# A four-layer graph kernel on 8 cores: the third layer's weight blocks are made by turning the standard deviations instead of the weights

## The chip, the cores and the metric

One Trainium2 chip, all 8 cores, the same program on each. The batch of 128 graphs is split by graphs, 16 to a core, and no core talks to another. The metric is the device time of the slowest core in microseconds (us). Each core has five engines that run their own instruction streams in order and meet through semaphores: PE (TensorE, matrix products), DVE (VectorE), ACT (ScalarE), POOL (GpSimd), and SP (SyncE), which issues transfers here.

## What is computed

Four layers, each followed by a residual and a layer norm. The change touches the third (L2 in the code). For every graph, with `x` of 64 nodes by 128 features and `adj` of 64 by 64:

```python
hi = einsum('bsh,hk->bsk', x, W1[:H]);  hj = einsum('bsh,hk->bsk', x, W1[H:])
h = relu(hi[:, :, None, :] + hj[:, None, :, :] + b1)
y = _layernorm(einsum('bijk,kl->bijl', h, W2) + b2, gamma, beta)   # rsqrt(var + 1e-5)
out = einsum('bij,bijh->bih', adj, y)
x = _layernorm(x + out)
```

Each pair (i, j) thus needs one number, 1/std of its row of 128 features; `adj[i, j] / std[i, j]` is the weight with which the pair's row enters node i's sum. The first layer has the same form of sum with plain `adj` as weights, the second is an attention over the neighbours, and the fourth one matrix product with `adj`.

## The kernel before, in words

A core holds its 16 graphs as 8 units of two graphs (NU = 8), in two groups of four units (NG = 2, GU = 4). All work stays in SBUF and PSUM; only small transfers run after the start.

**Variances (tiles 0 to 31, some 224 to 398 us).** The third layer goes over the pairs twice. The first pass only finds the variances. There are 32 tiles of 2048 pairs, 16 to a group (TILES = 16). A tile's path: DVE adds the two projections into one of four slots of `pairs` (`l2_form`, L1044); odd tiles are rectified by ACT (`l2_relu`, L1062), even ones (from 2 on) by DVE itself (`l2_clip_dve`, L1050); PE multiplies by the centred W2 in two halves (`l2_product`, L1079) into `wide[0]` and `wide[1]`; ACT squares each half (`l2_square`, L1086); PE sums the squares over features (`l2_mean`, L1098) into `scores[g]`, a PSUM bank of 128 rows by 512 columns, of whose rows 64 hold pairs.

The orders are written out by hand. PE per tile T: product(T, 0), mean(T-1), product(T, 1), then extras. ACT per tile T: square(T, 0), relu(T+2) where T+2 is odd, extras, square(T, 1). DVE runs ahead of PE by up to four slots: form(T) waits until product(T-4, 1) has read its slot.

Waits that matter: product(T, h) waits for square(T-1, h), mean(T) for square(T, 1), relu(T+2) for form(T+2).

**Weights, once per group.** When a group's 16 means are in, five steps make its weights. (1) ACT takes the square root of the whole bank into `std_rows` (`l2_std`, L1106). (2) DVE inverts it in four pieces of 128 columns (`l2_invert`, L1115). (3) POOL multiplies by `adj_rows` into `weights` (`l2_weigh`, L1121). (4) PE turns `weights` by four 128x128 transposes (`turn_weights`, L970). (5) ACT copies the result into `w_blocks` in two strided copies (`copy_blocks`, L980). `w_blocks` has the layout of `adj_blocks`: 128 partitions (parity and neighbour j) by 4 units of 128 columns in pairs, of which one column is zero. Its readers are the sum of weights (`l2_sum_pe`, L1128, and `l2_sum_act`), the windows of the second pass (`near_window`, L551) and the gather (`near_gather`, L476).

For group 0 these steps lie within the tiles of group 1. ACT's root stands in tile 17, DVE's four pieces stand after form (and clip) 20, 21, 22 and 23, PE's turn after product(22, 1), ACT's copies in tile 22, PE's sum after product(23, 1).

**Second pass (steps s = 16 to 23, one unit each, some 382 to 472 us).** Per step and k = 0 to 3, PE spreads one projection over a PSUM tile (`near_spread`, L412), DVE takes the maximum with the other into `pairs` (`near_form`, L608), PE sums with the windows (`near_weigh`, L459). Spreads take turns in PSUM banks, so a spread waits for the form that read its bank; the order on PE around the change is

```
s=16, k=3: spread(17,0,0), weigh(16,1)
s=17, k=0: weigh(16,2), spread(17,0,1)
s=17, k=1: spread(17,1,0), weigh(16,3), spread(17,1,1), project(19)
```

Group 1's steps lie here. The root follows mean(31); DVE's four pieces stand after the forms of (16,3) (two), (17,0) and (17,1); POOL's multiply stands behind `near_pool(16)`, and so before `near_pool(17)`, which selects the sums of step 16; PE's turn is behind (17,3); ACT's copies come in step 17, before window(20); the sum of weights is behind PE's (18,1). POOL per step: the base of the result two steps back (`near_base`, L686, L690), the selection of the step before (`near_select`, L643, L646), the join (L671), and the split of a later projection into three parts (`near_split`, L631 to L637), which SP then spreads out by small transfers (L734).

The functions that the change touches:

## Time and profile before

| what | value |
|---|---|
| time, median of 3 runs | 491.17 us (488.83 to 492.24) |
| the profiled execution's own time | 489.58 us |
| its span on the slowest core (core 2) | 487.7 us |
| spans of the other cores | 481.3 to 484.1 us |
| mean granted PE clock, core 2 and core 7 | 0.968 and 0.986 |
| busy on core 2: PE, DVE, ACT, POOL | 432.1, 393.3, 250.8, 220.1 us |

The profile is one execution on its slowest core. Times within it count from the start of the span. "Idle before" is the time in which the engine stood still ahead of an instruction, with what ended it. An fp32 product is shown as two instructions, so a tile half (two products) is "x4" and a mean (four) is "x8". The granted clock of PE is 1.00 at 2.4 GHz and 0.50 at 1.2 GHz. The time between the span and the execution's own time, 1.9 us, lies outside the program's instructions.

### The profile page before, as it was taken

What the parts mean: (1) busy time and instruction counts of PE and PEld (TensorE: products, weight loads), DVE (VectorE), ACT (ScalarE), POOL (GpSimd) and SP (SyncE); (2) the same over time, 40 slices, a digit from 0 to 9 for tenths busy, and PEclk for the clock granted to TensorE, in tenths of its full rate; (3) what the DMA queues carried; (4) which work ended last, traced back from release to release, by engine and by line L of the source; (5) the groups of instructions that cost most, each with busy time, mean ns of one, the idle gap of its engine ahead of it and who ended that gap; (6) DMA issues with size and microseconds to landing.
All of it is one profiled execution on the core that took longest, in us unless ns stands there. A gap on an engine that the chain in (4) does not pass through costs nothing.

```text
span 487.7 us, 7142 instructions; the slowest of 8 cores (481.3 to 487.7 us)
## 1 busy us (share of the span) xinstructions
PE 432.1 (89%) x2578; PEld 158.1 (32%) x2578; DVE 393.3 (81%) x404; ACT 250.8 (51%) x458; POOL 220.1 (45%) x312
## 2 busy tenths in 40 slices
PE   3787999999988799689899989999999998998882
PEld 2223333323322242133233423333343322432342
DVE  5799998998998889769889372778555379999886
ACT  3124335556534357567586577766767542453323
POOL 1343889878772677947002000001004015699451
PEclk9999999999999979879899999999999999999995
DMA  3730000000000000000000000000000000000001
GB/s 99 211 112 9 10 15 12 9 18 9 13 14 1 0 1 2 0 1 1 0 0 1 0 0 2 0 0 2 0 1 8 8 5 10 13 9 15 4 0 44
DMA packets 12490, 8.06 MB, mean 17 GB/s; under 512 B 10272, under 2 KB 11296, under 8 KB 12456
## 3 DMA queue, kind: packets, MB, share of 16 engines
q1 hardware_dynamic: 11672, 6.20, 4.9%
q0 software_dynamic: 352, 1.08, 0.7%
q8 instruction: 21, 0.34, 0.3%
q10 hardware_dynamic: 432, 0.33, 0.3%
q14 instruction: 13, 0.11, 0.1%
HBM read 4.72 MB, written 0.52 MB: 11 GB/s over the span
## 4 chain that ended last, share of the span: by engine, by line
PE 52%; DVE 27%; issue 9%; ACT 5%; POOL 4%; DMA 2%; DVEq 0%; ACTq 0%; POOLq 0%
PE wide L1079 21%; DVE pairs L608 20%; PE sums_b L459 6%; PE wide L412 4%; PE side L1098 3%; PE sums_b L1098 3%; POOL pool_tile L876 3%; PE side L893 2%; PE sums_b L893 2%; PE misc L376 2%; ACT pool_tile L1086 2%; DVE pairs L1044 1%; DMA rows<-in_row_pack 1%; DVE pairs L864 1%; PE misc L374 1%
## 5 line engine op out<-in xcount | busy, mean ns | idle before, releaser
L608 DVE TENSOR_TENSOR pairs<-wide,c_neg 128x1024 f32<-128x1024 f32 x141 | 165.6, 1214 | 13.0 <-PE wide L412 12.0
L1079 PE MATMUL wide<-pairs,w 128*128 128x512 f32 x256 | 122.6, 613 | 2.3 <-ACT pool_tile L1086 2.3
L1044 DVE TENSOR_TENSOR pairs<-p,q 128x2048 f32<-128x2048 f32 (+1 forms) x33 | 76.2, 2324 | 37.4 <-PE wide L1079 26.4
L459 PE MATMUL sums_b<-pairs,windows 128*32 128x512 f32 x768 | 102.3, 606 | 0.9 <-DVE pairs L608 0.7
L1086 ACT ACTIVATE pool_tile<-wide,cols 128x1024 f32<-128x1024 f32 x64 | 70.9, 1114 | 39.4 <-PE wide L1079 38.8
L412 PE MATMUL wide<-spread,sel 64*128 64x512 bf16 x296 | 56.2, 392 | 21.5 <-DVE pairs L608 16.4
L1079 PEld LDWEIGHTS wide<-pairs,w 128*128 128x128 f32 x256 | 45.2, 190 | 71.0 <-issue 65.9
L608 DVE TENSOR_TENSOR pairs<-side,c_neg 128x1024 f32<-128x1024 f32 x40 | 48.7, 1217 | 15.4 <-PE side L412 15.4
L559 ACT ACTIVATE r_sb<-sums_b,block_of 128x128 f32<-128x128 f32 x92 | 26.2, 368 | 54.6 <-PE sums_b L459 54.6
L876 POOL TENSOR_TENSOR pool_tile<-p,q 128x2048 f32<-128x2048 f32 x11 | 39.7, 3623 | 11.7 <-PE sums_b L893 6.6
L864 DVE TENSOR_TENSOR pairs<-p,wide 128x2048 f32<-128x2048 f32 x19 | 42.3, 2278 | 1.0 <-ACT wide L834 1.0
L412 PEld LDWEIGHTS wide<-spread,sel 64*128 64x128 bf16 x296 | 13.7, 93 | 84.4 <-DVE pairs L608 55.5
L1121 POOL TENSOR_TENSOR weights<-inv_rows,adj_rows 128x512 f32<-128x512 f32 x2 | 2.6, 1284 | 84.2 <-DVE inv_rows L1115 84.2
L631 POOL TENSOR_TENSOR a_full<-a_sb,rows 128x128 f32<-128x128 f32 x23 | 14.4, 625 | 55.3 <-ACT a_sb L533 55.2
L566 ACT COPY rt_sb<-misc 128x128 f32<-128x128 f32 x24 | 6.4, 266 | 60.4 <-PE misc L476 60.4
L643 POOL TENSOR_TENSOR r_half<-r_sb 128x256 f32<-128x256 f32 x23 | 16.9, 733 | 41.0 <-issue 28.9
L1062 ACT ACTIVATE pairs<-pairs 128x2048 f32<-128x2048 f32 x16 | 30.4, 1902 | 2.5 <-DVE pairs L1044 2.5
L434 POOL TENSOR_TENSOR pool_tile<-pool_tile,c_pos 128x1024 f32<-128x1024 f32 x11 | 26.0, 2368 | 10.0 <-ACT pool_tile L424 9.9
L459 PEld LDWEIGHTS sums_b<-pairs,windows 128*32 128x32 f32 x768 | 15.3, 108 | 28.9 <-issue 24.9
L881 ACT ACTIVATE pool_tile<-pool_tile 128x2048 f32<-128x2048 f32 x11 | 21.0, 1907 | 3.3 <-POOL pool_tile L876 3.2
L686 POOL TENSOR_SCALAR f_sums<-rows,node 128x128 f32<-128x128 f32 x32 | 19.1, 603 | 0.6
L1098 PE MATMUL side<-pool_tile,window_mean 128*32 128x512 f32 x128 | 17.3, 614 | 2.1 <-ACT pool_tile L1086 2.0
(199 smaller groups left out, 568.2 us busy)
## 6 DMA issues: line engine op xcount, KB each, us to landing
spread<-parts SPq DMA_DIRECT2D x142, 16.0 KB
w<-in_mats SPq DMA_DIRECT2D x1, 768.0 KB, 10.2
rows<-in_row_pack SPq DMA_DIRECT2D x1, 640.0 KB, 8.2
adj_rows<-in_adj_rows_d POOLq DMA_DIRECT2D x1, 512.0 KB, 4.2
adj_loops<-in_adj_diag POOLq DMA_DIRECT2D x1, 512.0 KB, 5.4
x<-in_x_nodes SPq DMA_DIRECT2D x1, 512.0 KB, 9.4
x_t<-in_x_feats SPq DMA_DIRECT2D x1, 384.0 KB, 7.5
adj_blocks<-in_adj_cross SPq DMA_DIRECT2D x1, 320.0 KB, 5.5
```

Source lines behind the costliest of these rows:

```text
L412: m = nc.tensor.matmul(near_bank(n)[:, h * CH:(h + 1) * CH], sel[of_half, b, :], spread[of_half, s % 2, k * CH:(k + 1) * CH], start=True, ...
L434: nc.gpsimd.tensor_tensor(at, at, c_pos[:, s % 4].unsqueeze(2).to_broadcast([P, 2, 4, D]), ALU.add) \
L459: m = nc.tensor.matmul(near_sums[32 * q:32 * q + 32, :], windows[:, s % 4, q, 32 * k:32 * k + 32], pairs[:, pairs_slot(s, k), at * CH:(at ...
L559: m = nc.scalar.activation(r_sb[:, e, :], near_sums[:, e * D:(e + 1) * D], ACT.Copy, scale=block_of[:, e:e + 1])
L608: nc.vector.tensor_tensor(pairs[:, pairs_slot(s, k), b * 2 * CH:(b + 1) * 2 * CH].rearrange("p (h i d) -> p h i d", h=2, d=D), near_bank(n ...
L864: nc.vector.tensor_tensor(tile_out(forms[:, form_slot("l1", g, n), :]), a, c, ALU.max).then_inc(l1["formed"], 1)
L876: nc.gpsimd.tensor_tensor(tile_out(pool_tile[:, m % 2, :]), a, c, ALU.subtract).then_inc(l1["pooled"], 1)
L1044: nc.vector.tensor_tensor(out_of[:, rows_of], a[:, rows_of], c[:, rows_of], ALU.add) \
L1062: nc.scalar.activation(slot, slot, ACT.Relu).then_inc(l2["relued"], 1)
L1079: m = nc.tensor.matmul(wide[h][:, c * CH:(c + 1) * CH], w[:, W2C, :], forms[:, form_slot("l2", tile), (2 * h + c) * CH:(2 * h + c + 1) * C ...
L1086: nc.scalar.activation(squares[:, tile % 2, h, :], wide[h][:, :], ACT.Square, bias=cols[:, C_B2C:C_B2C + 1]) \
L1098: m = nc.tensor.matmul(scores[g][32 * q:32 * q + 32, :], window_mean[:, 31 - t:63 - t], squares[:, tile % 2, q // 2, (q % 2) * CH:(q % 2 + ...
```

## The change

The square roots are turned, not the weights. PE transposes `std_rows` (four 128x128 transposes, `l2_turn`) into `misc` (group 0) or `proj` (group 1). DVE inverts straight out of that bank, only the columns that hold pairs: two pieces of 128 columns in place of four (`inv_cols`). POOL then multiplies `adj_blocks` by the inverses, each used for both columns of its pair, and writes `w_blocks` itself. ACT's copies and the tile `inv_rows` are gone; the readers of `w_blocks` wait for POOL's multiply.

The places move too. Group 0: PE's turn from tile 22 to tile 19, DVE's two pieces after forms 20 and 21. Group 1: PE's turn from behind (17,3) to behind (16,3), DVE's pieces after the forms of (17,0) and (17,1), POOL's multiply from ahead of `near_pool(17)` to behind it, and window(20) from ACT's step 17 to the start of its step 18's inputs.

```diff
@@ -545,7 +545,7 @@
             if s in (0, 3):
                 act.wait_ge(loaded["blocks" if s else "blocks_first"], 16)
             if l2b(s):
-                act.wait_ge(l2["blocks_out"], 2 * ((s % NU) // GU) + 2)
+                act.wait_ge(l2["weighed"], (s % NU) // GU + 1)
             after(act, near["weighted"], 4 * (s - 3))
             dst = windows[:, s % 4].rearrange("p q (k c) -> p q k c", k=4)[:, :, :, 0:8]
             nc.scalar.copy(dst, near_blocks(s).rearrange("p (q k m) -> p q k m", q=4, k=4)) \
@@ -1102,28 +1102,41 @@
         def l2_std(act, g):
             act.wait_ge(l2["scored"], TILES * (g + 1))
-            after(act, l2["inverted"], 4 * g)
+            after(act, l2["turned"], g)
             nc.scalar.activation(std_rows[:, :], scores[g][:, :], ACT.Sqrt, bias=cols[:, C_EPS:C_EPS + 1]) \
                 .then_inc(l2["std_out"], 1)
-        def l2_invert(v, g, piece):
+        def l2_turn(pe, g, bank):
+
+            pe.wait_ge(l2["std_out"], g + 1)
+            for i4 in range(4):
+                m = nc.tensor.transpose(bank[:, i4 * P:(i4 + 1) * P], std_rows[:, i4 * P:(i4 + 1) * P], ident[:, :])
+            m.then_inc(l2["turned"], 1)
+
+        def l2_invert(v, g, piece, bank):
             if piece == 0:
-                v.wait_ge(l2["std_out"], g + 1)
+                v.wait_ge(l2["turned"], g + 1)
                 after(v, l2["weighed"], g)
-            at = slice(piece * P, piece * P + P)
-            nc.vector.reciprocal(inv_rows[:, at], std_rows[:, at]).then_inc(l2["inverted"], 1)
+            half = TILES // 2
+            src = bank[:, :].rearrange("p (i q t) -> p t q i", i=4, q=4)[:, piece * half:(piece + 1) * half]
+            dst = inv_cols[:, piece * P:(piece + 1) * P].rearrange("p (t q i) -> p t q i", q=4, i=4)
+            nc.vector.reciprocal(dst, src).then_inc(l2["inverted"], 1)
         def l2_weigh(g_eng, g):
-            g_eng.wait_ge(l2["inverted"], 4 * (g + 1))
-            g_eng.wait_ge(l1["turned"], NG)
-            after(g_eng, l2["turned"], g)
-            nc.gpsimd.tensor_tensor(weights[:, :], inv_rows[:, :], adj_rows[:, g, :], ALU.mult) \
+            g_eng.wait_ge(l2["inverted"], 2 * (g + 1))
+            g_eng.wait_ge(l1["o_filled"], g + 1)
+
+            def both(t):
+                return t[:, group(g), :].rearrange("p u (x r) -> p (u x) r", r=2)
+
+            nc.gpsimd.tensor_tensor(both(w_blocks), both(adj_blocks),
+                                    inv_cols[:, :].unsqueeze(2).to_broadcast([P, 2 * P, 2]), ALU.mult) \
                 .then_inc(l2["weighed"], 1)
         def l2_sum_pe(pe, g, bank):
-            pe.wait_ge(l2["blocks_out"], 2 * g + 2)
+            pe.wait_ge(l2["weighed"], g + 1)
             for n, u in enumerate(units(g)):
                 m = nc.tensor.matmul(bank[:, n:n + 1], w_blocks[:, u, :], ones[:, :], start=True, stop=True)
             m.then_inc(l2["summed"], 1)
@@ -1310,7 +1323,7 @@
                 near_split(g_eng, s)
             for s in range(NEAR_L0, NEAR):
                 near_pool(g_eng, s)
-                if s == NEAR_L0:
+                if s == NEAR_L0 + 1:
                     l2_weigh(g_eng, 1)
                 if s == NEAR - 2:
                     l3_stage_pool(g_eng, 0)
@@ -1389,17 +1402,14 @@
                     norm_var(v, 1, 1)
                 if tile == 12:
                     norm_rstd(v, 1, 1)
-                if TILES + 4 <= tile < TILES + 8:
-                    l2_invert(v, 0, tile - TILES - 4)
+                if TILES + 4 <= tile < TILES + 6:
+                    l2_invert(v, 0, tile - TILES - 4, misc)
             for s in range(NEAR_L0, NEAR):
                 for k in range(4):
                     for b in range(2):
                         near_form(s, k, b, v)
-                    if (s, k) == (NEAR_L0, 3):
-                        l2_invert(v, 1, 0)
-                        l2_invert(v, 1, 1)
                     if s == NEAR_L0 + 1 and k < 2:
-                        l2_invert(v, 1, 2 + k)
+                        l2_invert(v, 1, k, proj)
                     if k == 2 and s - 2 >= NEAR_L0:
                         near_stats(v, s - 2)
                     if (s, k) == (NEAR_L0 + GU + 1, 3):
@@ -1526,8 +1536,6 @@
                     l2_lin_act(act, 1, tile - 11)
                 if tile == TILES + 1:
                     l2_std(act, 0)
-                if tile == TILES + 6:
-                    copy_blocks(act, l2, 0, misc)
                 if tile == TILES + 8:
                     l2_sum_act(act, 0, misc)
                 if tile == TILES + 7:
@@ -1559,9 +1567,9 @@
                 near_act_out(act, s)
                 if s == NEAR_L0 + 1:
                     near_copy_ac(act, s + 2)
-                    copy_blocks(act, l2, 1, proj)
-                    near_window(act, s + 3)
                 else:
+                    if s == NEAR_L0 + 2:
+                        near_window(act, s + 2)
                     near_act_in(act, s)
                 if s == NEAR_L0 + 2:
                     l2_sum_act(act, 1, proj)
@@ -1659,8 +1667,8 @@
                     l2_lin_pe(pe, 1, tile - 11)
                 if tile >= NG * TILES - 3:
                     near_spread(pe, NEAR_L0, 8 * NEAR_L0 + 2 * (tile - NG * TILES + 3) + 1)
-                if tile == TILES + 6:
-                    turn_weights(pe, l2, 0, misc)
+                if tile == TILES + 3:
+                    l2_turn(pe, 0, misc)
                 if tile == TILES + 7:
                     l2_sum_pe(pe, 0, misc)
                 if tile == TILES + 8:
@@ -1671,9 +1679,9 @@
             for s in range(NEAR_L0, NEAR):
                 for k in range(4):
                     near_pe(pe, s, k)
-                    if (s, k) == (NEAR_L0 + 1, 3):
+                    if (s, k) == (NEAR_L0, 3):
                         pe.wait_ge(near["maxed"], maxed_through(NEAR_L0, 2))
-                        turn_weights(pe, l2, 1, proj)
+                        l2_turn(pe, 1, proj)
                     if (s, k) == (NEAR_L0 + 2, 1):
                         l2_sum_pe(pe, 1, proj)
                     if (s, k) == (NEAR - 2, 3):
```

## Rows read from the trace of the kernel before

**Rows 1.** The page, busy time of each engine over the span.

```profile
PE 432.1 (89%) x2578; PEld 158.1 (32%) x2578; DVE 393.3 (81%) x404; ACT 250.8 (51%) x458; POOL 220.1 (45%) x312
```

**Rows 2.** Stretches: us, busy us (xinstructions) of PE, PEld, DVE, ACT, POOL, PEclk, DMA share, GB/s.

```profile
320.00:340.00 20.00, 20.00 (x69) 7.05 (x68) 15.93 (x11) 13.89 (x12) 1.29 (x1) 1.00 0.00 1
...
400.00:420.00 20.00, 17.95 (x136) 6.64 (x134) 19.26 (x20) 5.99 (x22) 11.26 (x23) 1.00 0.05 11
```

**Rows 3.** Chain that ended last, 336 to 349 us: start us, us, what.

```profile
336.13 1.00 PE sums_b L1098 x8
...
348.30 0.45 PE misc L970 x4
```

**Rows 4.** Timeline of DVE, 320 to 329 us: start us, us, what [idle before].

```profile
320.54 2.29 DVE L1044 TENSOR_TENSOR pairs<-p,q 128x2048 f32<-128x2048 f32 x1 [1.89 <-PE wide L1079]
322.87 1.23 DVE L1050 TENSOR_SCALAR pairs<-pairs 128x2048 f32<-128x2048 f32 x1
325.78 0.95 DVE L1115 RECIPROCAL inv_rows<-std_rows 128x128 f32<-128x128 f32 x1 [1.68 <-ACT std_rows L1106]
326.65 2.23 DVE L1044 TENSOR_TENSOR pairs<-p,q 128x2048 f32<-128x2048 f32 x1
```

**Rows 5.** Timeline of PE, 332 to 352 us.

```profile
332.43 3.70 PE L1079 MATMUL wide<-pairs,w 128*128 128x512 f32 x8
336.06 1.07 PE L1098 MATMUL sums_b<-pool_tile,window_mean 128*32 128x512 f32 x8
...
346.31 1.98 PE L1079 MATMUL wide<-pairs,w 128*128 128x512 f32 x4
348.13 0.60 PE L970 MATMUL misc<-ident,weights 128*128 128x128 f32 x4
...
350.76 1.06 PE L1098 MATMUL sums_b<-pool_tile,window_mean 128*32 128x512 f32 x8 [0.31 <-ACT pool_tile L1086]
```

**Rows 6.** Timeline of ACT, 325 to 336 us, and its copies at 348.77.

```profile
325.07 0.68 ACT L1106 ACTIVATE std_rows<-side,cols 128x512 f32<-128x512 f32 x1
...
332.55 1.90 ACT L1062 ACTIVATE pairs<-pairs 128x2048 f32<-128x2048 f32 x1
334.45 1.11 ACT L1086 ACTIVATE pool_tile<-wide,cols 128x1024 f32<-128x1024 f32 x1
...
348.77 0.80 ACT L980 COPY w_blocks<-misc 64x256 f32<-64x256 f32 x2 [2.23 <-PE misc L970]
```

**Rows 7.** Timeline of PE after two pauses, 200 to 239 us.

```profile
200.81 1.93 PE L893 MATMUL sums_b<-pool_tile,window_a 128*32 128x512 f32 x8 [2.85 <-ACT pool_tile L881]
...
234.07 3.31 PE L1079 MATMUL wide<-pairs,w 128*128 128x512 f32 x4 [2.29 <-ACT pool_tile L1086]
237.31 1.35 PE L1098 MATMUL side<-pool_tile,window_mean 128*32 128x512 f32 x8
```

**Rows 8.** The stretch after the second pause (columns of rows 2).

```profile
234.00:236.00 2.00, 1.93 (x3) 0.97 (x4) 1.97 (x2) 0.93 (x1) 0.00 (x0) 0.63 0.00 0
```

**Rows 9.** Timeline of PE on core 7, the first of these pauses.

```profile
199.30 1.06 PE L893 MATMUL sums_b<-pool_tile,window_a 128*32 128x512 f32 x8 [2.84 <-ACT pool_tile L881]
```

**Rows 10.** Chain that ended last, 401 to 414 us.

```profile
401.92 0.34 PE wide L412 x2
...
413.18 0.39 PE wide L412 x2
```

**Rows 11.** Timeline of DVE, 399 to 404 us.

```profile
399.33 1.75 DVE L1115 RECIPROCAL inv_rows<-std_rows 128x128 f32<-128x128 f32 x2
401.00 2.51 DVE L608 TENSOR_TENSOR pairs<-wide,c_neg 128x1024 f32<-128x1024 f32 x2
```

**Rows 12.** Timeline of POOL, 407 to 417 us.

```profile
407.52 1.28 POOL L1121 TENSOR_TENSOR weights<-inv_rows,adj_rows 128x512 f32<-128x512 f32 x1 [6.43 <-DVE inv_rows L1115]
...
415.91 0.73 POOL L643 TENSOR_TENSOR r_half<-r_sb 128x256 f32<-128x256 f32 x1 [1.42 <-issue]
```

**Rows 13.** POOL's other 512-element multiply, by its line: ns min/median/max.

```profile
L963 POOL TENSOR_TENSOR weights<-score_c,row_inv x2: 1042/2010/2979, 206.4 to 257.0; 128x512 f32<-128x512 f32 x2
```

More of the change, by code:

```diff
@@ L269, in program @@
         std_rows = sb("std_rows", [P, CH])
-        inv_rows = sb("inv_rows", [P, CH])
+        inv_cols = sb("inv_cols", [P, 2 * P])
         n_full = sb("n_full", [P, NU, 2, D])
@@ L312, in program @@
         l2 = sems("l2", "staged lin_filled lin_out formed clipped relued y_filled squared scored std_out inverted weighed "
-                        "turned blocks_out summed sum_out")
+                        "turned summed sum_out")
         l3 = sems("l3", "staged xs_in gathered gathered_out o_filled o_sum x_new y_dve y_act")
```

## The prediction, made before the changed kernel was run

> **What bounds the kernel now.** I read the page first, then the table of stretches, then the chain that ended last, and last the timelines of single engines around the two places where the change works. The page shows PE as the busiest engine [rows 1], but the change works in two stages with different limits. Around 320 to 340 us, where group 0's weights are made, PE is busy 20.00 of 20 us at full clock, while DVE and ACT have idle time [rows 2]. The chain runs through PE there, and the four transposes of the old weights are a piece of it [rows 3]. So in this stage DVE time saved is worth nothing, and any pause of PE is paid in full. Around 400 to 420 us, group 1's place, DVE is busy 19.26 of 20 us and PE 17.95 [rows 2]; there the chain goes back and forth between the two [rows 10].
>
> **Group 0: what goes.** Two of four reciprocals leave DVE, which waits for PE anyway there: nothing. ACT's two copies took 0.80 us at 348.77 [rows 6], after ACT had waited for the turn. They made square(22, 1) late, and mean(22) on PE started after 0.31 us of idle time [rows 5]. This 0.31 us goes. PE's turn of 0.45 us [rows 3] is only moved, from tile 22 to tile 19: nothing by itself.
>
> **Group 0: what the new place of the turn does.** Here I see the main effect. DVE runs ahead of PE. The four reciprocals of before stand behind forms 20 to 23, so the form ahead of the first one is form 20: it started at 320.54, when PE had read slot 16, and the first reciprocal followed at 325.78, as soon as ACT's root (325.07, 0.68 us) allowed it [rows 4, 6]. That root was tile 17's extra. Now the first reciprocal waits for PE's turn, which stands in PE's order behind product(19, 1). The turn of before stands behind product(22, 1), so the mean after it, at 350.76, is mean(22); three tiles earlier, 336.06 is mean(19), and the block at 332.43 is product(19, 1) and product(20, 0) [rows 5]. Behind the waiting reciprocal in DVE's queue stands form 21; relu 21 needs that; and relu 21 stands in ACT's order ahead of square(19, 1), for which mean(19) waits. So PE's next work after product(20, 0) hangs on DVE's wait for PE itself. Step by step:
> - product(19, 1) takes 1.82 us (346.31 to 348.13 for the same half), so the turn starts at 332.43 + 1.82 = 334.25 and its last transpose ends 0.60 later, at 334.85 [rows 5].
> - The waiting engine started 0.04 us after such an end (ACT at 348.77 after 348.73) [rows 5, 6]: the reciprocal starts at 334.89. From a reciprocal's start to the next form 0.87 us [rows 4]: form 21 starts at 335.76, and with 2.29 us ends at 338.05.
> - relu 21 starts at about 338.09, square(19, 1) 1.90 us later (332.55 to 334.45) at 339.99, and with 1.11 us it ends at 341.10 [rows 6]. With 0.05 us to PE, mean(19) starts at 341.15 in place of 336.06: 5.09 us late. PE has the turn and product(20, 0) done by about 336.6, so some 4.5 us are a pause.
> - From mean(19) to mean(22) before: 350.76 - 336.06 = 14.70 us, of which 0.45 was the turn and 0.31 ACT's lateness, so 13.94 without them [rows 3, 5]. After: 341.15 + 13.94 = 355.09, or **+4.3 us** at mean(22).
> The four slots refill during the pause, PE then goes on at its own pace to the second pass, and no idle time of PE lies on the way in which 4.3 us could be won back (the table of stretches has PE at 20 of 20) [rows 2]. The bounds: the reciprocal from PSUM with a stride is not in the trace. If its 128 elements took a plain form's time for 2048 (2.29), the pause would grow by 1.4; if they took the share of a form of 128 elements, it would shrink by 0.7 [rows 4]. I take the SBUF reciprocal's 0.87, since the element count is the same.
>
> **The clock after the pause.** In this trace PE fell to half clock after pauses of this kind. After 2.85 us eight instructions took 1.93 us, where the same took 1.06 on core 7; after 2.29 us four took 3.31 in place of 1.98, and the next eight 1.35 in place of 1.07 [rows 5, 7, 9]. The granted clock reads 0.63 there [rows 8]. The second case cost 1.33 + 0.28 = 1.6 us. On core 7 the first pause, 2.84 us long, cost nothing [rows 9], so the bounds of this term are 0 and, for a fall twice as long, 3.2. I take **+1.6 us**: core 2, which sets the time, paid it, and this pause is longer than both.
> The Trainium skill (TensorE: Matmul & The Clock Gate, section "HAM oscillation — how this bites in real kernels") describes the loop in which matrix work outruns its supply, the array falls to half rate during the wait, and the next group starts cold, at half the throttled time as the price. By it the price would be due on all cores; by core 7's row alone it would be nothing, and the whole sum below 1.6 us smaller. The trace bears the rule out on core 2, and the pause on core 7 shows that it needn't come each time.
>
> **Group 1.** Two reciprocals (399.33 to 401.00) leave DVE ahead of form (17,0,0) [rows 11]. But DVE's next form, (17,0,1), waited for PE's spread in the chain (401.92 + 0.34 = 402.26) [rows 10], while DVE itself was free at about 402.14. So DVE, freed 0.9 us sooner (its next spread comes only at about 400.1), only waits longer. And PE's turn now stands between weigh(16, 1) and weigh(16, 2), ahead of that very spread: its 0.45 us [rows 3] makes it 402.71. From there DVE goes on as before, with the two reciprocals that stay. The turn's old place behind (17,3) doesn't give the time back: the chain shows the spread at 413.18 waiting for DVE [rows 10], so PE had a little slack there. I put this at **+0.4 us**. Bounds: -1.74 (two reciprocals of 0.87, if PE were not late) and +0.45.
>
> **POOL.** Its multiply took 1.28 us [rows 12]. The new one has as many elements but an operand that is repeated in twos, which the trace doesn't show; the nearest row, with an operand repeated along 64, took 1.04 and 2.98 us [rows 13]. I take 2 us. In group 1 it starts at about 408 (DVE's second reciprocal ends there), and the next thing that matters behind it is the selection at 415.91, which had 1.42 us of idle time ahead of it and follows some 1.9 us of base work; even 5 us would be hidden. If that cover were gone, each further us would delay PE's sum of weights by as much. The selection of step 16 no longer waits for the weights, but its taker on PE comes in PE's order after work that DVE paces: nothing. ACT's copies and window(20) lie beside idle ACT time: nothing. In group 0, PE's sum of weights is four tiles away: nothing.
>
> **Sum.** 489.58 (the profiled execution) + 4.3 + 1.6 + 0.4 = 495.9 us. The median of the runs before is 1.6 above this execution, which I count half, since the median is of three runs only: **496.7 us**, or 1.1% above the median.
>
> **Rivals.**
> - *No stall* (0.13). DVE's wait is covered, as it would be if forms 21 and 22 were already in their slots: then only -0.3 and +0.4 remain, 489.7 us. For it: DVE has four slots of lead and idle time. Against: form 21 stands behind the wait by the order of the program.
> - *Faster* (0.05). Group 1's stretch is really paced by DVE, and the two reciprocals come off it: 489.58 - 1.74 - 0.31 = 487.5 us. It decides if spread (17,0,1) is out before 401.3, where DVE would be free for it, and group 0's wait costs nothing. For it: DVE 19.26 of 20 us [rows 2]. Against: the chain through PE at 401.92 [rows 10]. It alone is under 1%.
> - *A second slow stretch* (0.12). The clock stays low twice as long (1.6 more), or POOL's repeated operand costs so much that the sum of weights waits: from 497.5 to 500 us.
> - *My forecast* (0.70): 494 to 498.5 us.
>
> **How the numbers follow.** A measurement of this kernel tells about 1%, 4.9 us, from no change. My forecast's 6.3 us passes that unless the clock holds (4.7 us), which I give a fifth of its 0.70: 0.14 within 1%, 0.56 beyond. With the first rival (0.13) and most of the second (0.04) within, and the third (0.12) beyond, less 0.02 that I leave for what I don't see on the fast side (with the last 0.01 of the second): slower 0.66, same 0.31, faster 0.03. The range 490.0 to 500.0 us takes in the upper half of the first rival and most of the third.
>
> **What would show it.** Right: a pause of PE of 4 to 5 us ahead of one mean, some 9 us after the root of group 0, ended by ACT's square; a DVE idle time of some 10 us ahead of the first reciprocal, released by PE; granted clock 0.5 just after; two reciprocals per group; mean(22) about 4.3 us later against ACT's root of group 0, or nearer 6 with the clock; form (17,0,1) released by PE with more idle time before it. Wrong: PE at 20 of 20 us through that stage, or PE waiting for POOL's multiply at the sum of weights.

## The result

The changed kernel is slower: 494.69 us in the median against 489.32, a ratio of 1.0117 with a 95% interval of 1.0086 to 1.0149, so 4.2 to 7.3 us on the median before. The forecast had 496.7 us. Its profiled execution took 494.21 us, the span of its slowest core (core 3 here, core 2 before) is 492.3 us. Busy time tells nothing of it: PE has the same 432 us of work as in [rows 1], DVE 3.2 us less.

```profile
PE 432.3 (88%) x2578; PEld 157.7 (32%) x2578; DVE 390.1 (79%) x400; ACT 249.2 (51%) x454; POOL 220.7 (45%) x312
```

**Group 0.** Where the time went is seen in three timelines of the same ten microseconds. DVE's (start us, us, what, idle before) has the clip of tile 20, and then nothing until PE's turn, against 1.68 us of waiting for ACT's root in [rows 4]:

```profile
321.20 1.23 DVE L1050 TENSOR_SCALAR pairs<-pairs 128x2048 f32<-128x2048 f32 x1
333.22 0.96 DVE L1124 RECIPROCAL inv_cols<-misc 128x128 f32<-128x128 f32 x1 [10.79 <-PE misc L1113]
334.09 2.23 DVE L1044 TENSOR_TENSOR pairs<-p,q 128x2048 f32<-128x2048 f32 x1
...
337.10 2.23 DVE L1044 TENSOR_TENSOR pairs<-p,q 128x2048 f32<-128x2048 f32 x1
339.36 2.07 DVE L1050 TENSOR_SCALAR pairs<-pairs 128x2048 f32<-128x2048 f32 x1
```

ACT's has the root, and the rectifying of form 21 only after that form:

```profile
323.40 0.68 ACT L1106 ACTIVATE std_rows<-side,cols 128x512 f32<-128x512 f32 x1
...
336.36 1.91 ACT L1062 ACTIVATE pairs<-pairs 128x2048 f32<-128x2048 f32 x1 [5.37 <-DVE pairs L1044]
338.17 2.10 ACT L1086 ACTIVATE pool_tile<-wide,cols 128x1024 f32<-128x1024 f32 x2
```

PE's has the turn (now L1113) behind product(19, 1), then product(20, 0), and a pause of 4.42 us ahead of mean(19), where PE had none in [rows 5]:

```profile
332.58 0.60 PE L1113 MATMUL misc<-ident,std_rows 128*128 128x128 f32 x4
333.02 1.88 PE L1079 MATMUL wide<-pairs,w 128*128 128x512 f32 x4
339.32 1.59 PE L1098 MATMUL sums_b<-pool_tile,window_mean 128*32 128x512 f32 x8 [4.42 <-ACT pool_tile L1086]
340.84 4.82 PE L1079 MATMUL wide<-pairs,w 128*128 128x512 f32 x8
...
354.85 1.06 PE L1098 MATMUL sums_b<-pool_tile,window_mean 128*32 128x512 f32 x8
```

The chain of waits walks the same circle, PE, DVE, ACT, PE, with the turn as its start:

```profile
332.74 0.45 PE misc L1113 x4
...
333.22 0.96 DVE inv_cols L1124
334.18 2.16 DVE pairs L1044
...
338.17 1.10 ACT pool_tile L1086
...
339.32 1.59 PE sums_b L1098 x8
```

Counted from ACT's root of group 0, mean(19) starts 339.32 - 323.40 = 15.92 us later, against 336.06 - 325.07 = 10.99 before [rows 5, 6]: 4.93 us late (5.09 were forecast). The products behind the pause take 4.82 us where [rows 5] has 3.70, and the granted clock (the last but two of the columns) shows why:

```profile
338.00:340.00 2.00, 0.68 (x8) 0.16 (x8) 1.97 (x2) 2.00 (x3) 2.00 (x1) 0.93 0.00 0
340.00:342.00 2.00, 2.00 (x10) 0.64 (x3) 2.00 (x2) 0.27 (x1) 0.34 (x1) 0.50 0.00 0
342.00:344.00 2.00, 2.00 (x5) 0.91 (x4) 1.64 (x2) 0.01 (x1) 0.00 (x0) 0.72 0.00 0
344.00:346.00 2.00, 2.00 (x8) 0.54 (x10) 2.00 (x1) 1.40 (x2) 0.00 (x0) 1.00 0.00 0
```

By these rows PE lost (0.07 + 0.50 + 0.28) x 2 = 1.7 us of its clock. Mean(22) starts 354.85 - 323.40 = 31.45 us behind the root against 350.76 - 325.07 = 25.69: **+5.8 us**, where 4.3 + 1.6 were forecast. All cores show it. From the root of group 0 to that of group 1 it was 72.8 us on each of the eight before, and is 78.6 to 79.5 us now: 78.6 on cores 1, 3 and 6, and 79.1 to 79.5 on the five others. These two sets differ in the clock: between 330 and 350 us it was granted at 0.91 on the three, at 0.83 on the five.

**Group 1.** ACT's root of group 1 is the zero for this stage. In the timeline of the kernel before it is

```profile
397.90 0.69 ACT L1106 ACTIVATE std_rows<-sums_b,cols 128x512 f32<-128x512 f32 x1 [1.42 <-PE sums_b L1098]
```

and in that of the changed kernel

```profile
401.98 0.69 ACT L1106 ACTIVATE std_rows<-sums_b,cols 128x512 f32<-128x512 f32 x1 [1.42 <-PE sums_b L1098]
```

In the changed kernel's timelines PE's turn stands ahead of the sum weigh(16, 2), behind which the spread of (17,0,1) comes, and DVE waits 1.68 us for that spread. PE's timeline, then DVE's:

```profile
405.08 0.66 PE L1113 MATMUL side<-ident,std_rows 128*128 128x128 f32 x4
405.67 1.06 PE L459 MATMUL sums_b<-pairs,windows 128*32 128x512 f32 x8
```

DVE's rows are the forms (17,0,0), (17,0,1) and (18,2,0):

```profile
404.20 1.22 DVE L608 TENSOR_TENSOR pairs<-wide,c_neg 128x1024 f32<-128x1024 f32 x1 [0.69 <-PE wide L412]
407.10 1.22 DVE L608 TENSOR_TENSOR pairs<-wide,c_neg 128x1024 f32<-128x1024 f32 x1 [1.68 <-PE wide L412]
...
421.86 2.54 DVE L608 TENSOR_TENSOR pairs<-wide,c_neg 128x1024 f32<-128x1024 f32 x2 [0.61 <-PE wide L412]
```

Form (17,0,1) starts 407.10 - 401.98 = 5.12 us behind the root, against 402.3 - 397.9 = 4.4 before [rows 10]. Form (18,2,0) starts at 19.88 us against 19.23 in the kernel before, by its row

```profile
417.13 2.54 DVE L608 TENSOR_TENSOR pairs<-wide,c_neg 128x1024 f32<-128x1024 f32 x2 [0.42 <-PE wide L412]
```

and the first residual sum of the fourth layer at 78.8 against 78.1: **+0.65 us**, the forecast's term being 0.4.

**POOL.** Its multiply (now L1133) took two quite different times:

```profile
337.26 3.08 POOL L1133 TENSOR_TENSOR w_blocks<-adj_blocks,inv_cols 128x512 f32<-128x512 f32 x1 [78.97 <-DVE inv_cols L1124]
...
412.99 1.16 POOL L1133 TENSOR_TENSOR w_blocks<-adj_blocks,inv_cols 128x512 f32<-128x512 f32 x1
```

### The profile page after: what moved, and what is told of

It reads as the page before. It is cut to its first block, busy times and chain, and to the rows that moved or that the text cites. A ratio compares the mean times of both kernels' runs of the same rounds, so it can differ in the third digit from the quotient of the medians.

```text
span 492.3 us, 7134 instructions; the slowest of 8 cores (488.6 to 492.3 us)
## 1 busy us (share of the span) xinstructions
PE 432.3 (88%) x2578; PEld 157.7 (32%) x2578; DVE 390.1 (79%) x400; ACT 249.2 (51%) x454; POOL 220.7 (45%) x312
## 4 chain that ended last, share of the span: by engine, by line
PE 51%; DVE 29%; issue 9%; ACT 5%; POOL 4%; DMA 2%; DVEq 0%; ACTq 0%; POOLq 0%
DVE pairs L608 21%; PE wide L1079 20%; PE sums_b L459 6%; PE wide L412 4%; PE sums_b L1098 3%; PE side L1098 3%; DVE pairs L864 2%; POOL pool_tile L876 2%; PE side L893 2%; DVE pairs L1044 2%; PE misc L376 2%; ACT pool_tile L1086 2%; DMA rows<-in_row_pack 1%; PE misc L374 1%; PE side L796 1%
## 5 line engine op out<-in xcount | busy, mean ns | idle before, releaser
L459 PE MATMUL sums_b<-pairs,windows 128*32 128x512 f32 x768 | 104.0, 614 | 0.9 <-DVE pairs L608 0.7
L1133 POOL TENSOR_TENSOR w_blocks<-adj_blocks,inv_cols 128x512 f32<-128x512 f32 x2 | 4.2, 2120 | 79.0 <-DVE inv_cols L1124 79.0
L1098 PE MATMUL sums_b<-pool_tile,window_mean 128*32 128x512 f32 x128 | 17.6, 622 | 4.6 <-ACT pool_tile L1086 4.4
L1050 DVE TENSOR_SCALAR pairs<-pairs 128x2048 f32<-128x2048 f32 x15 | 19.2, 1283 | 0.5
```

What stands on the lines that cost most here:

```text
L459: m = nc.tensor.matmul(near_sums[32 * q:32 * q + 32, :], windows[:, s % 4, q, 32 * k:32 * k + 32], pairs[:, pairs_slot(s, k), at * CH:(at ...
L1098: m = nc.tensor.matmul(scores[g][32 * q:32 * q + 32, :], window_mean[:, 31 - t:63 - t], squares[:, tile % 2, q // 2, (q % 2) * CH:(q % 2 + ...
```

## The experiments

The time of a run goes by its slowest core, and that one varies by some us with the clock it was granted long before the change's place: in the kernel before, the root of group 0 comes at 318.7 us on core 7 (mean granted clock 0.986) and at 325.1 on core 2 (0.968). So beside the times I use distances within the profile: from ACT's root of group 0 to its root of group 1 ("root to root"), and from the latter to form (18,2,0). Each is the same on all eight cores to 0.03 us, but for root to root in the changed kernel. The rows below are of each run's slowest core.

| run | root to root, us | root 1 to form (18,2,0), us | ratio to before, 95% interval |
|---|---|---|---|
| before | 72.83 | 19.23 | 1 |
| changed | 78.6 to 79.5 | 19.88 | 1.0117 [1.0086, 1.0149] |
| turn in tile 18 | 72.45 | 19.88 | 1.0032 [1.0000, 1.0064] |
| relu behind the square | 74.98 | | 1.0051 [1.0017, 1.0085] |
| inverts behind 23, 24 | 72.45 | | 1.0019 [0.9984, 1.0054] |
| pause filled, nine | 80.17 | | 1.0181 [1.0114, 1.0247] |
| pause filled, four | 76.93 | | one execution |
| before, two reciprocals fewer | 72.83 | 19.23 | one execution |
| turn behind (17,1) | 72.45 | 19.15 | 0.9971 [0.9939, 1.0004] |
| early spread | 72.45 | 18.35 | 0.9947 [0.9918, 0.9976] |
| both | 72.45 | 18.59 | 0.9965 [0.9934, 0.9995] |

The theory: group 0's new place of the turn holds up DVE, and by the orders of the queues PE itself; group 1's new place stands in front of the spread on which DVE waits. The main rival: the new operations cost the time themselves, the reciprocals out of PSUM or POOL's strided write.

**1. The turn one tile earlier.**

```diff
-                if tile == TILES + 3:
+                if tile == TILES + 2:
                     l2_turn(pe, 0, misc)
```

> The changed kernel with PE's turn of group 0 one tile earlier (behind product(18, 1)); all else as changed. Theory (the pause comes from the order: DVE's first reciprocal waits for PE's turn, form 21 stands behind it): the turn ends some 4.6 us earlier, the pause of 4.4 us and the half clock behind it go; from ACT's root of group 0 to that of group 1 it is 72 to 73 us in place of 78.6, and the time falls by 5 to 6 us, to between the kernel before less 0.5 us and the kernel before plus 1 us. Rival (the reciprocals out of PSUM, or POOL writing the blocks, cost the time wherever the turn stands): root to root stays near 78 us and the time 5 us above the kernel before.

PE's timeline has no pause left: mean(18) and mean(19), behind the turn, follow their products without idle time.

```profile
328.38 0.60 PE L1113 MATMUL misc<-ident,std_rows 128*128 128x128 f32 x4
...
330.63 1.06 PE L1098 MATMUL sums_b<-pool_tile,window_mean 128*32 128x512 f32 x8
...
335.25 1.07 PE L1098 MATMUL sums_b<-pool_tile,window_mean 128*32 128x512 f32 x8
```

DVE still waits for the turn, but where it has time:

```profile
329.01 0.96 DVE L1124 RECIPROCAL inv_cols<-misc 128x128 f32<-128x128 f32 x1 [6.17 <-PE misc L1113]
```

Root to root is 72.45 us, 0.38 less than before, which is what ACT's copies had cost (0.31 was forecast, their idle time alone). The same instructions, one tile apart: +6 us or nothing. The rival falls. The time is 1.6 us above the kernel before by the ratio, where I expected 1 at most; the interval, 0 to 3.1 us, holds that, and group 1's part (below) is still in it.

**2. The other end of the same wait.** The turn stays in tile 19; DVE's two pieces go behind forms 23 and 24.

```diff
-                if TILES + 4 <= tile < TILES + 6:
-                    l2_invert(v, 0, tile - TILES - 4, misc)
+                if TILES + 7 <= tile < TILES + 9:
+                    l2_invert(v, 0, tile - TILES - 7, misc)
```

> The changed kernel with DVE's two reciprocals of group 0 behind forms 23 and 24 in place of 20 and 21; the turn stays in tile 19. Theory: form 23 waits for product(19, 1) anyway, so the turn is done when the first reciprocal comes; no wait of DVE for the turn over 0.3 us, no pause of PE, root to root 72 to 73 us, time within 1 us of the kernel before. Rival (the reading of PSUM or the write by POOL costs the time): root to root stays over 76 us.

Again 72.45 us, and DVE's timeline shows the reciprocal straight behind form 23, without a wait:

```profile
334.70 2.29 DVE L1044 TENSOR_TENSOR pairs<-p,q 128x2048 f32<-128x2048 f32 x1 [1.07 <-PE wide L1079]
336.92 0.95 DVE L1124 RECIPROCAL inv_cols<-misc 128x128 f32<-128x128 f32 x1
```

So it is the distance between turn and reciprocal in the two queues that counts, not the place of either.

**3. ACT's order.** In tile 19 alone the rectifying of form 21 goes behind square(19, 1).

```diff
-                if relu_next and tile >= 4:
+                if relu_next and tile >= 4 and tile != TILES + 3:
                     l2_relu(act, tile + 2)
...
-                if relu_next and tile < 4:
+                if relu_next and (tile < 4 or tile == TILES + 3):
                     l2_relu(act, tile + 2)
```

> The changed kernel with one swap on ACT: in tile 19 the rectifying of form 21 stands behind square(19, 1) and not ahead of it. Theory (mean(19) waits only because ACT's order puts relu 21 ahead of its square): mean(19) starts on time, PE's only pause is one of 0.5 to 1.5 us ahead of product(21, 0), the clock holds, root to root 73.5 to 74.5 us, the time 4 to 5.5 us under the changed kernel. Rival (PE needs form 21 itself, by whatever order): the pause moves to product(21, 0) with some 4 us, and root to root stays at 77 us or more.

PE's timeline of this run, with mean(19), product(21, 0) and mean(21):

```profile
335.08 1.06 PE L1098 MATMUL sums_b<-pool_tile,window_mean 128*32 128x512 f32 x8
...
339.66 1.96 PE L1079 MATMUL wide<-pairs,w 128*128 128x512 f32 x4 [1.60 <-ACT pool_tile L1086]
...
346.87 1.06 PE L1098 MATMUL sums_b<-pool_tile,window_mean 128*32 128x512 f32 x8 [0.63 <-ACT pool_tile L1086]
```

Mean(19) is on time, 335.08 - 323.65 = 11.43 us behind the root (10.99 and the turn's 0.45), and the pause is 1.60 us ahead of product(21, 0). So most of the 4.4 us came by ACT's order, as the forecast had it. The 1.60 us that are left end with a square too, square(20, 0), which in ACT's order still comes behind the rectifying of form 21. Root to root, 74.98, is above the 74.5 that I expected, and the time, 3.7 us under the changed kernel's median, short of the 4. A second pause of 0.63 us comes ahead of mean(21). By the timelines it follows from the clip of tile 22, which took 2.06 us (below, under what was not expected); form 23, its rectifying and the square stand behind it. No run shows that pause without the long clip.

**4. The clock's share.** Work without use is put into the pause: products into a bank that is free then.

```diff
+                if tile == TILES + 4:
+                    pe.wait_ge(l2["lin_out"], 3 * NG)
+                    for _ in range(9):
+                        nc.tensor.matmul(proj, w[:, W2C, :], p2[:, 0, :], start=True, stop=True)
                 if tile > 0:
                     l2_mean(pe, tile - 1)
```

> The changed kernel with nine idle products (128x512, results thrown away) on PE between product(20, 0) and mean(19), 4.1 us of work inside the pause of 4.4 us. Theory (the pause costs twice: 4.3 us of waiting and 1.6 us of half clock after it): the granted clock stays 1.00, mean(19) starts at the same distance from the root of group 0 as in the changed kernel, and root to root falls by 1.3 to 2 us, to 76.8 to 77.5 us; time 1 to 2 us under the changed kernel. Rival (the clock loss costs nothing, since ACT or DVE sets the pace while the slots refill): root to root stays within 0.5 us of 78.6.

This one missed: I had taken 0.45 us for a product, which is what one of its two instructions takes. The nine took 7.8 us and made mean(19) late by 3.2 us more; root to root rose to 80.17 us, and the median of four executions was 497.1 us. The run told only that PE then went on at full clock. With four:

> As the run with nine idle products, but four of them: nine took 7.8 us and overfilled the pause; four should take 3.5 us. Theory: the clock stays 1.00, mean(19) starts 15.9 us behind the root of group 0 as in the changed kernel, root to root 76.8 to 77.1 us (78.6 to 79.5 in the changed one), so the half clock costs 1.6 to 2.5 us. Rival (the clock loss is free): 78 us or more.

PE's timeline of that run, with the four products (L1657), mean(19) and the products behind it:

```profile
334.93 3.60 PE L1657 MATMUL side<-p,w 128*128 128x512 f32 x8
339.52 1.06 PE L1098 MATMUL sums_b<-pool_tile,window_mean 128*32 128x512 f32 x8 [0.99 <-ACT pool_tile L1086]
340.51 3.70 PE L1079 MATMUL wide<-pairs,w 128*128 128x512 f32 x8
```

Mean(19) starts 339.52 - 323.60 = 15.92 us behind the root, the same as in the changed kernel, but the products behind it take 3.70 us, and root to root is 76.93 us on all cores. So the wait alone costs 76.93 - 72.83 = 4.1 us (4.3 forecast), both net of what ACT's copies had cost, and the half clock after it the rest, 1.6 to 2.5 us (1.6 forecast) by core. In the changed kernel the clock fell on each of the eight cores; here it is 1.00 from 330 to 350 us on each.

**5. What the reciprocals of group 1 were worth.** The kernel before, without the first two of the four. Half of group 1's weights are then made with group 0's inverses.

```diff
-                    if (s, k) == (NEAR_L0, 3):
-                        l2_invert(v, 1, 0)
-                        l2_invert(v, 1, 1)
...
-            if piece == 0:
+            if piece == 2 * g:
...
-            g_eng.wait_ge(l2["inverted"], 4 * (g + 1))
+            g_eng.wait_ge(l2["inverted"], 4 + 2 * g)
```

> The kernel before without the first two of its four reciprocals of group 1 (those behind the forms of (16,3)); half of group 1's weights are then made with group 0's inverses, so this part of the computation is left out. Theory (they stood where DVE waits for PE anyway): form (17,0,0) starts 0.9 us sooner, form (17,0,1) at 4.4 us behind the root as before, form (18,2,0) at 19.1 to 19.3 us: no gain over 0.15 us. Rival (DVE's time paces the stretch): 17.4 to 18 us.

DVE's timeline of this run (root of group 1 at 395.79), with the forms (17,0,0), (17,0,1) and (18,2,0):

```profile
398.01 1.22 DVE L608 TENSOR_TENSOR pairs<-wide,c_neg 128x1024 f32<-128x1024 f32 x1 [0.70 <-PE wide L412]
400.18 1.22 DVE L608 TENSOR_TENSOR pairs<-wide,c_neg 128x1024 f32<-128x1024 f32 x1 [0.95 <-PE wide L412]
...
415.02 2.54 DVE L608 TENSOR_TENSOR pairs<-wide,c_neg 128x1024 f32<-128x1024 f32 x2 [0.43 <-PE wide L412]
```

Form (17,0,0) starts 0.9 us sooner behind the root (398.01 - 395.79 = 2.22 against 401.00 - 397.90 = 3.10), (17,0,1) and (18,2,0) where they were. 1.75 us of DVE work in a stretch where DVE is busy 96% of the time were worth nothing.

**6. The turn of group 1 out of the way.** On top of the turn in tile 18:

```diff
-                    if (s, k) == (NEAR_L0, 3):
+                    if (s, k) == (NEAR_L0 + 1, 1):
                         pe.wait_ge(near["maxed"], maxed_through(NEAR_L0, 2))
                         l2_turn(pe, 1, proj)
...
-                    if s == NEAR_L0 + 1 and k < 2:
-                        l2_invert(v, 1, k, proj)
+                    if s == NEAR_L0 + 1 and 1 <= k < 3:
+                        l2_invert(v, 1, k - 1, proj)
```

> The kernel with group 0's turn in tile 18, and group 1's turn moved from behind (16,3) to behind (17,1), where PE waited 0.69 us for DVE; DVE's two pieces of group 1 behind the forms of (17,1) and (17,2). Theory (group 1 costs because PE's turn stands ahead of spread (17,0,1), on which DVE waits): from the root of group 1 to form (17,0,1) it is again 4.4 us as in the kernel before (5.1 in the changed one), to form (18,2,0) 19.1 to 19.4 us (19.9 in the changed one, 19.2 before), and the time is 0.4 to 0.9 us under the kernel with the turn in tile 18 alone. Rival (the cost of group 1 is window(20) on ACT or POOL's multiply behind the selection): the distance to (18,2,0) stays near 19.9.

DVE's timeline of this run (root of group 1 at 395.82), with the forms from (17,0,1) on and (18,2,0):

```profile
400.21 3.49 DVE L608 TENSOR_TENSOR pairs<-wide,c_neg 128x1024 f32<-128x1024 f32 x3 [0.95 <-PE wide L412]
...
414.97 2.54 DVE L608 TENSOR_TENSOR pairs<-wide,c_neg 128x1024 f32<-128x1024 f32 x2 [0.61 <-PE wide L412]
```

Form (17,0,1) is back at 400.21 - 395.82 = 4.39 us, (18,2,0) at 19.15. Group 1's +0.65 us was the turn in front of that spread, not window(20) or POOL's multiply, which stayed in the order that the change gave them. DVE's pieces moved with the turn, but form (17,0,1) stands ahead of them in either order. The time fits the distances (0.46 us under the kernel before) by its interval only.

**7. The spread earlier.** On top of the turn in tile 18; the turn of group 1 as changed.

```diff
                 near_spread(pe, s + 1, two + 1)
+                near_spread(pe, s + 1, two + 2)
...
-            if not early and not near_ring(s):
+            if not early and not near_ring(s) and (s, k) != (NEAR_L0 + 1, 0):
```

> The kernel with group 0's turn in tile 18, and spread (17,0,1) issued right behind spread (17,0,0), ahead of weigh(16, 1); group 1's turn stays behind (16,3). Theory (the two reciprocals taken from DVE are worth nothing because DVE then only waits for that spread): now they pay; form (17,0,1) starts some 3.3 to 3.6 us behind the root, form (17,2,0) about 8.6 to 9 (10.2 in the changed kernel), form (18,2,0) 18.2 to 18.7 (19.9), and the time is 1 to 1.6 us under the kernel with the turn in tile 18 alone, 0.5 to 1.3 us under the kernel before. Rival (DVE's time there isn't what sets the pace): form (18,2,0) stays within 0.3 us of 19.9.

DVE's timeline of this run (root of group 1 at 396.08; the edit moves line numbers by one):

```profile
398.30 2.35 DVE L609 TENSOR_TENSOR pairs<-wide,c_neg 128x1024 f32<-128x1024 f32 x2 [0.70 <-PE wide L412]
400.57 0.95 DVE L1125 RECIPROCAL inv_cols<-side 128x128 f32<-128x128 f32 x1
...
414.43 2.54 DVE L609 TENSOR_TENSOR pairs<-wide,c_neg 128x1024 f32<-128x1024 f32 x2 [0.61 <-PE wide L412]
```

Both forms of (17,0) now run without a wait between them, and the first reciprocal lies in DVE's wait for the next spread. Form (18,2,0) starts at 18.35 us, 0.9 us sooner than before, and the kernel beats the one before: 0.9947 with an interval of 0.9918 to 0.9976. The distances account for 0.38 + 0.88 = 1.3 us of that; the interval begins at 1.2. The early spread with all four reciprocals, in the kernel before, wasn't run. By its rows there was little to win there without taking reciprocals away: its two forms of (17,0) took 2.51 us together [rows 11], and the next two, without a wait, 2.29.

**8. Both remedies.** The diffs of 6 and 7 together.

> Both remedies of group 1 together with group 0's turn in tile 18: spread (17,0,1) right behind (17,0,0), group 1's turn behind (17,1), DVE's pieces behind the forms of (17,1) and (17,2). Theory (the stretch is paced in turn by PE and DVE): the turn leaves PE's way ahead of spread (17,1,0), form (17,1,0) starts 4.5 us behind the root (5.4 with the early spread alone), form (18,2,0) at 17.6 to 18.1 us (18.35), and the time is 0 to 0.7 us under the kernel with the early spread alone, 1 to 2 us under the kernel before. Rival (with the early spread DVE alone sets the pace): form (18,2,0) stays at 18.2 to 18.5 us.

DVE's timeline of this run (root of group 1 at 395.50):

```profile
397.72 4.93 DVE L609 TENSOR_TENSOR pairs<-wide,c_neg 128x1024 f32<-128x1024 f32 x4 [0.70 <-PE wide L412]
402.72 0.96 DVE L1125 RECIPROCAL inv_cols<-side 128x128 f32<-128x128 f32 x1
...
414.09 2.54 DVE L609 TENSOR_TENSOR pairs<-wide,c_neg 128x1024 f32<-128x1024 f32 x2 [0.61 <-PE wide L412]
```

Form (18,2,0) starts at 18.59, 0.24 us later than with the early spread alone, outside the ranges of both theory and rival, but nearer to the rival's. The theory's first step came: form (17,1,0) starts 4.61 us behind the root. The end of it missed. Four forms now run with hardly a gap, but both reciprocals stand behind them, where DVE has no wait to hide one in; with the early spread alone the first of them lay in the wait for spread (17,1,0). That this gains nothing is seen; why it comes out 0.24 us later, and not level, stays open. The times of the two can't be told apart.

**9. POOL's cover.** The changed kernel with group 1's multiply three times over.

```diff
-            nc.gpsimd.tensor_tensor(both(w_blocks), ...
+            for n in range(3 if g == 1 else 1):
+                after(g_eng, l2["again"], n)
+                m = nc.gpsimd.tensor_tensor(both(w_blocks), ...
```

> The changed kernel with POOL's multiply of group 1 done three times over (the same values), 2.3 us more on POOL ahead of the base of step 16. Theory (POOL has about 4 us of idle time behind it, so its price is covered): the distances from the root of group 1 to form (18,2,0), 19.9 us, and to the first residual of the fourth layer, 78.8 us, stay within 0.2 us. Rival (POOL's new multiply is part of group 1's cost): both grow by 1 us or more.

POOL's timeline of this run, with the three multiplies and the selection of step 17:

```profile
417.82 3.64 POOL L1135 TENSOR_TENSOR w_blocks<-adj_blocks,inv_cols 128x512 f32<-128x512 f32 x3
...
425.46 0.73 POOL L643 TENSOR_TENSOR r_half<-r_sb 128x256 f32<-128x256 f32 x1 [1.77 <-issue]
```

Three multiplies take 3.64 us, POOL's idle time ahead of the selection shrinks from 4.25 to 1.77 us, and both distances stay: 19.88 and 78.8 us. POOL's price is covered, as forecast. Its times aren't compared: on its slowest core the root of group 1 came at 406.8 us, against 397.0 on core 0, so what that execution lost lies ahead of the multiply.

## Why the prediction came out as it did

**The pause of group 0** came by the steps given. DVE waited 10.79 us for the turn ("some 10"), PE 4.42 us for ACT's square (4.5). Moving either end of the wait by a tile or three removes it (1, 2), and swapping two of ACT's instructions removes most of it (3). Its price without the clock was 4.1 us, forecast 4.3. One sign was put wrongly: the pause was to be "some 9 us after the root", which by the prediction's own steps is where the turn starts (334.25 - 325.07); the pause begins at 336.6 - 325.07 = 11.5 us there, and began at 334.90 - 323.40 = 11.5.

**The clock** fell on all eight cores and cost 1.6 to 2.5 us, forecast 1.6 from core 2's row; the bound of nothing, taken from core 7, didn't come true on any. The 1.6 held on cores 1, 3 and 6, of which core 3 was the slowest of the profiled execution. On the other five the clock was low for about twice as long (0.83 against 0.91 from 330 to 350 us), the first condition of the rival *a second slow stretch*. It cost them 2.1 to 2.5 us, not the 3.2 of the prediction's bound, for part of it lay in the pause: on core 4 the granted clock is 0.50 from 334 us on, and mean(19) starts only at 335.08. So the size of this term was in part luck of the core. The Trainium skill (TensorE: Matmul & The Clock Gate, section "HAM oscillation — how this bites in real kernels") puts the price of such a wait at half of the throttled time. The rows of core 3 agree: clock lost for 1.7 us of work by the windows, 78.58 - 76.93 = 1.65 us by the distances. On the five others the same sum is twice as large and the price isn't, so there the rule gives too much.

**Group 1** was right in direction and reason, with the term somewhat small: 0.65 us for 0.4. The part mis-sized is the turn in its new place, which held up the sums behind it by 405.67 - 405.08 = 0.59 us where I had taken 0.45 from the chain, and the form by 0.73. That the two reciprocals are worth nothing there is shown by leaving them out (5), and by making them pay (7), with the very condition that the rival *faster* named: the spread out before DVE is free.

**POOL** was sized at 2 us, between the 1.04 and 2.98 us of [rows 13], and took 3.08 and 1.16. Neither lay on the way, so nothing came of it. But the two values weren't the spread of one price: they go by what DVE does at the time (last section).

**The level.** The terms measured within the program add up to 4.1 + 0.65 and 1.6 to 2.5 for the clock, so 6.4 to 7.2 us; the medians differ by 5.4 us, and the interval goes from 4.2 to 7.3. So the two agree without being equal. The forecast of 496.7 us lies 2.0 above the measured 494.69. About 1.1 us of that is the level: I set out from 489.58 and half of the 1.6 us to the first median, and the median of ten runs before was 489.32. The rest is the difference of 6.3 and 5.4. The two profiled executions show where such a difference comes from: the spans are 492.3 - 487.7 = 4.6 us apart, of which root to root adds 5.75 and what stands behind it 0.5, while the root of group 0 came 325.07 - 323.40 = 1.67 us sooner, ahead of anything that the change touches. So how near 496.7 came to 494.69 says little by itself; the distances are what bears out the terms.

## What to carry to other kernels

When a step is handed to another engine, look where in its queue each engine is at that moment: a producer that runs four tiles ahead must not wait for a consumer's side product of the newest tile, for what stands behind its wait is what the consumer needs next. The stall then goes round by every in-order queue on the way, here a rectifying ahead of a square. And a high busy share doesn't make an engine's time worth saving: first see which wait ended ahead of the next instruction, then either shorten that or leave it.

## What the runs showed of the hardware that was not expected

POOL's multiply and DVE's work get in each other's way. In group 0 the multiply took 3.08 us, beside a form of DVE with two SBUF operands that ran to 339.33, and 1.16 us in group 1, beside forms that read PSUM. The clip of tile 22, which DVE started at 339.36 while POOL was at work until 340.34, took 2.07 us where clips took 1.23 in [rows 4]. The Trainium skill (SBUF — State Buffer, section "Who interferes with whom") states that the two share a pair of ports, which one of them holds for a whole instruction while the other fully blocks. The rows agree: the multiply ends 1.0 us after DVE's form, and the clip 1.1 us after the multiply, little less than either takes undisturbed. Experiment 2 shows the opposite order, where the multiply starts first:

```profile
344.27 1.16 POOL L1133 TENSOR_TENSOR w_blocks<-adj_blocks,inv_cols 128x512 f32<-128x512 f32 x1 [84.07 <-DVE inv_cols L1124]
344.40 3.18 DVE L1044 TENSOR_TENSOR pairs<-p,q 128x2048 f32<-128x2048 f32 x1 [0.21 <-PE wide L1079]
```

Now the multiply keeps its 1.16 us and the form pays, 3.18 us in place of 2.29. The two values of [rows 13] were of the same kind: the multiply of 2.98 us ran beside such forms of DVE, the one of 1.04 us beside forms that read one operand from PSUM. In the changed kernel nothing waited for the multiply or the clip; in experiment 3 the late clip stands ahead of the pause of 0.63 us, and its price there is read from the timelines alone.

A strided reciprocal out of PSUM costs what one out of SBUF does: 0.94 to 0.96 us for 128 elements, against 0.95 in [rows 4].
